# The last step of each layer on 448 columns a half instead of 512

**Trace summary.** How to read it: one execution, slowest core, us unless ns; L and a number is a source line. 1 busy time by engine, 2 the same in 40 slices (tenths; PEclk the granted TensorE clock), 3 DMA queues, 4 the chain that set the end, 5 groups by cost and what they waited for, 6 DMA issues and landing times.

```text
span 5349.0 us, 123803 instructions
## 1 busy us (share of the span) xinstructions
PE 5190.8 (97%) x45328; PEld 2959.8 (55%) x45328; DVE 3236.0 (60%) x5517; ACT 1894.8 (35%) x3586; POOL 2768.8 (52%) x2166
## 2 busy tenths in 40 slices
PE   6999999999999999999999999999999999999999
PEld 4464564745647456474564745647456474554745
DVE  5575655656556565565655656566565655656556
ACT  2242332424324243242432424324243342433424
POOL 3826628265381753817438174381744717347183
PEclk9999999999999999999999999999999999999999
DMA  4022140221402214032140321403123130231403
GB/s 108 14 70 52 26 103 13 70 52 26 105 10 70 52 26 105 13 74 46 32 99 13 76 43 35 96 14 88 30 48 83 22 94 16 61 70 26 101 5 72
DMA packets 599836, 288.95 MB, mean 54 GB/s; under 512 B 567920, under 2 KB 572528, under 8 KB 599280
## 3 DMA queue, kind: packets, MB, share of 16 engines
q1 hardware_dynamic: 599280, 281.17, 22.9%
HBM read 128.53 MB, written 100.66 MB: 43 GB/s over the span
## 4 chain that ended last, share of the span: by engine, by line
PE 96%; DVE 2%; issue 1%; ACT 1%; DMA 0%; POOL 0%; SPq 0%; DVEq 0%; ACTq 0%; POOLq 0%
PE bank L518 58%; PE bank L494 6%; PE bank L703 6%; PE bank L509 4%; PE bank L632 4%; PE bank L638 4%; PE bank L717 3%; PE bank L715 3%; PE bank L692 3%; PE bank L511 2%; DVE S L803 1%; DVE S L801 1%; ACT O L759 0%; DMA T<-x 0%; DVE S L307 0%
## 5 line engine op out<-in xcount | busy, mean ns | idle before, releaser
L518 PE MATMUL bank<-S,M 64*64 64x512 f32 (+1 forms) x15552 | 1830.7, 555 | 59.3 <-DVE S L803 26.7
L518 PE MATMUL bank<-O,M 64*64 64x512 f32 (+1 forms) x15552 | 1827.1, 556 | 1.6
L801 DVE SCALAR_TENSOR_TENSOR S<-bank,prm,S 128x512 f32<-128x512 f32 x1152 | 858.1, 745 | 1356.3 <-PE bank L518 1356.3
L759 ACT ACTIVATE O<-bank,prm 128x512 f32<-128x512 f32 (+1 forms) x1296 | 803.3, 650 | 2307.8 <-PE bank L518 2270.3
L518 PEld LDWEIGHTS bank<-S,M 64*64 64x64 f32 x15552 | 735.9, 133 | 1029.2 <-issue 1005.3
L518 PEld LDWEIGHTS bank<-O,M 64*64 64x64 f32 x15552 | 740.0, 133 | 828.2 <-issue 809.4
L445 POOL TENSOR_SCALAR S<-S,prm 128x1024 f32<-128x1024 f32 (+1 forms) x432 | 1131.8, 2620 | 0.1
L803 DVE SCALAR_TENSOR_TENSOR S<-bank,prm,S 128x512 f32<-128x512 f32 x1152 | 864.9, 751 | 40.5
L441 POOL TENSOR_TENSOR mark<-const 1x1 f32<-1x1 f32 x432 | 79.9, 185 | 1266.0 <-PE bank L518 1266.0
L448 POOL TENSOR_SCALAR S<-S,prm 128x512 f32<-128x512 f32 x384 | 596.6, 1554 | 0.0
L415 POOL TENSOR_TENSOR w_in<-w_in,const 128x768 f32<-128x768 f32 x16 | 23.5, 1467 | 1084.7 <-DMA par_in<-par 1084.7
(11 more groups left out here) (64 smaller groups left out, 4661.9 us busy)
## 6 DMA issues: line engine op xcount, KB each, us to landing
T<-x SPq DMA_DIRECT2D x68, 768.0 KB, 8.3
T<-x SPq DMA_DIRECT2D x34, 1536.0 KB, 14.2
ring_own<-S SPq DMA_DIRECT2D x384, 128.0 KB, 2.4
out<-ring_own SPq DMA_DIRECT2D x256, 192.0 KB, 3.4
out<-O SPq DMA_DIRECT2D x240, 192.0 KB, 3.0
w_in<-w SPq DMA_DIRECT2D x48, 384.0 KB, 3.0
out<-O SPq DMA_DIRECT2D x16, 144.0 KB, 2.2
hw_in<-hw SPq DMA_DIRECT2D x16, 96.0 KB, 2.4
```

The lines of the kernel that those rows point to most:

```text
L518: return mm(o[c * NB:(c + 1) * NB, 0:n], m[r * NB:(r + 1) * NB, col:col + NB], v[r * NB:(r + 1) * NB], start=start, stop=stop)
L759: act.activation(O1[s % 2][0:rows, t, 0:n], mix_bank(t)[0:rows, 0:n], ACT.Relu, bias=bias).then_inc(o1_ready, 1)
L801: dve.scalar_tensor_tensor(v, y, q[0:rows, hi:hi + 1], v, ALU.max, ALU.add).then_inc(upper_added, 1)
```

**Starting point.**

| | before |
|---|---|
| median of 3 runs | 5351.1 us (5350.59 to 5351.61) |
| profiled execution | 5351.2 us, span 5349.0 us |
| PE (TensorE matmul) busy | 5190.8 us, 97% |
| DVE (VectorE) busy | 3236.0 us, 60% |
| POOL (GpSimd) busy | 2768.8 us, 52% |
| ACT (ScalarE) busy | 1894.8 us, 35% |
| granted TensorE clock, mean | 0.999 |
| DMA | mean 54 GB/s |

**Task.**

```python
xs = jnp.fft.rfft2(xf32, axes=(1, 2)).reshape(B, H, Wm, NUM_HEADS, BLOCK)   # H = 128, Wm = 65
...
o1r = relu(einsum(xr, w1[0]) - einsum(xi, w1[1]) + b1[0])
o1i = relu(einsum(xi, w1[0]) + einsum(xr, w1[1]) + b1[1])
o2r = einsum(o1r, w2[0]) - einsum(o1i, w2[1]) + b2[0]
o2i = einsum(o1i, w2[0]) + einsum(o1r, w2[1]) + b2[1]
...
out = jnp.fft.irfft2(softshrink(o2r) + 1j * softshrink(o2i), s=(H, W), axes=(1, 2)) + bias
...
Xh = f.real - f.imag                                   # layer 3, with f = fft2(x)
o2 = einsum(relu(einsum(Xh, w1[0]) + b1[0]), w2[0]) + b2[0]
```

**Change tried.** In the last plain step of each layer (position 58) the seven positions are cut into two halves of 448 columns, which is three and a half positions each; all other steps stay at 512. Part A's halves lie back to back in S. Part B's tile of that step stays 512 columns wide: the lower half takes its columns 0 to 447, the upper half columns 64 to 511 (`LAG` is 64), so that its slots hold positions 58 to 61 and 61 to 64. Matmuls of that step, the Hartley layer's too, run on 448 columns; ReLU, bias and shrinking do so for part A and stay at 512 for part B. The forward transform of the upper half makes three positions instead of four. In the inverse transform, the turned tile of part B is copied with four copies instead of two, and this tile is moved from the end of its eight tiles to their start, which gives it to VectorE instead of ScalarE.

```diff
 EDGES = len(GROUPS) // 2
 GROUPS[EDGES:EDGES] = [(0, 1)]
+COLS = [min(2 * n, KW - p) * HALF for p, n in GROUPS]
+LAG = [n * P - cols for (_, n), cols in zip(GROUPS, COLS)]
 N_G = len(GROUPS)
...
 PLAIN = [g for g in range(N_G) if g != EDGES]
-T_TILES = [(g, t) for g in PLAIN for t in range(2)] + [(EDGES, 0)] + [(g, 2) for g in PLAIN]
+T_TILES = [(g, t) for g in PLAIN for t in range(2)] + [(EDGES, 0)] + [(g, 2) for g in PLAIN[-1:] + PLAIN[:-1]]
 T_EDGE = T_TILES.index((EDGES, 0))
 T_BANKS = (0, 1, 2, 7, 3, 4, 5)
...
+        def both(g):
+            at = GROUPS[g][0] * P
+            return St[:, at:at + 2 * COLS[g]]
+
         def lower(g):
-            p, n = GROUPS[g]
-            return SA[:, p:p + n, :]
+            return both(g)[:, 0:COLS[g]]
 
         def upper(g):
-            p, n = GROUPS[g]
-            return SA[:, p + n:p + 2 * n, :]
+            return both(g)[:, COLS[g]:2 * COLS[g]]
 
         def part_b(g):
-            return SB[:, slots_b(g):slots_b(g) + GROUPS[g][1], :]
+            at = (SLOTS + slots_b(g)) * P
+            return St[:, at:at + GROUPS[g][1] * P]
 
         def take_b(copy, j, e):
             g, i = b_tile(j)
-            o = (lower(g), upper(g), part_b(g))[i]
-            n = o.shape[1] * P
-            copy(o.rearrange("p k s -> p (k s)"), b_bank(j)[:, 0:n]).then_inc(b_taken[e], 1)
+            p, n = GROUPS[g]
+            o = (St[:, p * P:(p + n) * P], St[:, (p + n) * P:min(p + 2 * n, KW) * P], part_b(g))[i]
+            copy(o, b_bank(j)[:, 0:o.shape[1]]).then_inc(b_taken[e], 1)
...
                 if p + 2 * n <= KW:
                     last = copy(ZT[:, P - CB:CB, im:im + 2 * n].rearrange("p c (h s) -> p c h s", h=2), part)
                 else:
-                    copy(ZT[:, P - CB:CB, im:im + n], part[:, :, 0, :])
-                    last = copy(ZT[:, P - CB:CB, im + n:im + 2 * n - 1], part[:, :, 1, 0:n - 1])
+
+                    copy(ZT[:, P - CB:CB, im:im + n - 1], part[:, :, 0, 0:n - 1])
+                    copy(ZT[0:HALF, P - CB:CB, im + n - 1], part[0:HALF, :, 0, n - 1])
+                    copy(ZT[HALF:P, P - CB:CB, im + n - 1], part[HALF:P, :, 1, 0])
+                    last = copy(ZT[:, P - CB:CB, im + n:im + 2 * n - 1], part[:, :, 1, 1:n])
             last.then_inc(t_taken[e], 1)
...
-                    im, b = diff[i % DIFFS], part_b(i)
-                    sp.dma_start(im[0:P - CB, 0:2 * n, :], SA[CB:P, p:p + 2 * n, :]).then_inc(im_moved[i % DIFFS], 16)
-                    sp.dma_start(im[P - CB:CB, 0:n, :], b[0:NB]).then_inc(im_moved[i % DIFFS], 16)
-                    sp.dma_start(im[P - CB:CB, n:2 * n, :], b[NB:P]).then_inc(im_moved[i % DIFFS], 16)
+                    im, b, cols = diff[i % DIFFS], part_b(i), COLS[i]
+                    sp.dma_start(im[0:P - CB, 0:2 * cols], both(i)[CB:P]).then_inc(im_moved[i % DIFFS], 16)
+                    sp.dma_start(im[P - CB:CB, 0:cols], b[0:NB, 0:cols]).then_inc(im_moved[i % DIFFS], 16)
+                    sp.dma_start(im[P - CB:CB, cols:2 * cols], b[NB:P, LAG[i]:LAG[i] + cols]).then_inc(im_moved[i % DIFFS], 16)
...
-                v = SA[:, p:p + 2 * n, :]
+                v = both(g)
...
-                v = diff[i % DIFFS][:, 0:2 * n, :]
-                pool.tensor_tensor(v, SA[0:CB, p:p + 2 * n, :], v, ALU.subtract).then_inc(diff_ready, 1)
+                v = diff[i % DIFFS][:, 0:2 * COLS[i]]
+                pool.tensor_tensor(v, both(i)[0:CB], v, ALU.subtract).then_inc(diff_ready, 1)
...
-                    for i in range(n):
+                    for i in range(min(n, KW - p - n) if t == 1 else n):
                         o = b_bank(j)[:, i * P:(i + 1) * P]
-                        k_upper = min(p + n + i, KW - 1)
                         if t < 2:
-                            last = mm(o, T[:, (p + i, k_upper)[t], 0:P], mat["dft_h"], start=True, stop=True)
+                            last = mm(o, T[:, p + t * n + i, 0:P], mat["dft_h"], start=True, stop=True)
                         else:
+
                             mm(o[0:NB], T[:, p + i, P:], mat["dft_h"], start=True, stop=True)
-                            last = mm(o[NB:P], T[:, k_upper, P:], mat["dft_h"], start=True, stop=True)
+                            last = mm(o[NB:P], T[:, min(p + n, KW - n) + i, P:], mat["dft_h"], start=True, stop=True)
                     last.then_inc(b_done, 1)
...
             def quad(o, r, c, m, col, v, start=False, stop=False):
 
-                n = v.shape[-1] * (v.shape[1] if len(v.shape) == 3 else 1)
-                return mm(o[c * NB:(c + 1) * NB, 0:n], m[r * NB:(r + 1) * NB, col:col + NB], v[r * NB:(r + 1) * NB],
+                return mm(o[c * NB:(c + 1) * NB], m[r * NB:(r + 1) * NB, col:col + NB], v[r * NB:(r + 1) * NB],
                           start=start, stop=stop)
+
+            def of_b(g, v, p):
+
+                return v[:, p * LAG[g]:p * LAG[g] + COLS[g]]
...
                 g, m, swap = s % N_G, M[s // N_G % 2][:, 0, :], s % 2
-                va, vb = (lower(g), upper(g)), part_b(g)
+                va, vb = (lower(g), upper(g)), [of_b(g, part_b(g), p) for p in range(2)]
+                oa, ob = [mix_bank(p)[:, 0:COLS[g]] for p in range(2)], [of_b(g, mix_bank(2), p) for p in range(2)]
                 n0 = 3 * s + 3 * max(0, s - 1)
                 for c in range(2):
                     r = p = c ^ swap
-                    quad(mix_bank(p), r, c, m, W_AA + NB * c, va[p], start=True)
-                    last = quad(mix_bank(2), 1 - r, c, m, W_AB, va[p], start=True)
+                    quad(oa[p], r, c, m, W_AA + NB * c, va[p], start=True)
+                    last = quad(ob[p], 1 - r, c, m, W_AB, va[p], start=True)
                 last.then_inc(round_done, 1)
                 for c in range(2):
                     r = p = c ^ swap
-                    quad(mix_bank(p), r, c, m, W_BA + NB * c, vb)
-                    last = quad(mix_bank(1 - p), 1 - r, c, m, W_AA + NB * c, va[1 - p], start=True)
+                    quad(oa[p], r, c, m, W_BA + NB * c, vb[r])
+                    last = quad(oa[1 - p], 1 - r, c, m, W_AA + NB * c, va[1 - p], start=True)
                 last.then_inc(round_done, 1)
                 wait_for_round(u, n0 + 1)
                 for c in range(2):
                     r = p = c ^ swap
-                    quad(mix_bank(2), r, c, m, W_AB, va[p])
-                    last = quad(mix_bank(1 - p), 1 - r, c, m, W_BA + NB * c, vb)
+                    quad(ob[p], r, c, m, W_AB, va[p])
+                    last = quad(oa[1 - p], 1 - r, c, m, W_BA + NB * c, vb[1 - r])
                 last.then_inc(round_done, 1)
                 wait_for_round(u, n0 + 2)
                 for c in range(2):
                     r = p = c ^ swap
-                    quad(mix_bank(p), 1 - r, c, m, W_AA + NB * c, va[p], stop=True)
-                    last = quad(mix_bank(2), r, c, m, W_BB, vb, stop=True)
+                    quad(oa[p], 1 - r, c, m, W_AA + NB * c, va[p], stop=True)
+                    last = quad(ob[p], r, c, m, W_BB, vb[r], stop=True)
...
             def mlp_rounds(u, s):
-                m, swap, n = M[s // N_G % 2][:, 1, :], s % 2, first_tile(s)
-                cols = GROUPS[s % N_G][1] * P
-                va, vb = [O1[s % 2][:, i, 0:cols] for i in range(2)], O1[s % 2][:, 2, 0:cols]
+                g, m, swap, n = s % N_G, M[s // N_G % 2][:, 1, :], s % 2, first_tile(s)
+                va = [O1[s % 2][:, i, 0:COLS[g]] for i in range(2)]
+
+                vb = [of_b(g, O1[s % 2][:, 2, :], r ^ swap) for r in range(2)]
+                oa, ob = [mlp_bank(n + p)[:, 0:COLS[g]] for p in range(2)], [of_b(g, mlp_bank(n + 2), p) for p in range(2)]
                 n0 = 3 * min(s + 2, N_COMPLEX) + 3 * s
                 for c in range(2):
                     r = c ^ swap
-                    quad(mlp_bank(n + 2), r, c, m, W_BB, vb, start=True)
-                    last = quad(mlp_bank(n + c), 1 - r, c, m, W_AA + NB * c, va[c], start=True)
+                    quad(ob[c], r, c, m, W_BB, vb[r], start=True)
+                    last = quad(oa[c], 1 - r, c, m, W_AA + NB * c, va[c], start=True)
                 last.then_inc(round_done, 1)
                 wait_for_round(u, n0 + 1)
                 for c in range(2):
                     r = c ^ swap
-                    quad(mlp_bank(n + 2), r, c, m, W_AB, va[c])
-                    last = quad(mlp_bank(n + 1 - c), 1 - r, c, m, W_BA + NB * c, vb)
+                    quad(ob[c], r, c, m, W_AB, va[c])
+                    last = quad(oa[1 - c], 1 - r, c, m, W_BA + NB * c, vb[1 - r])
...
             def hartley_mix(s):
-                g = s % N_G
-                n = GROUPS[g][1]
+                g, cols = s % N_G, COLS[s % N_G]
                 for i in range(2):
-                    mm(mix_bank(i)[0:CB, 0:n * P], HM[0:CB, HM_1], diff[g % DIFFS][:, i * n:(i + 1) * n, :], start=True,
+                    mm(mix_bank(i)[0:CB, 0:cols], HM[0:CB, HM_1], diff[g % DIFFS][:, i * cols:(i + 1) * cols], start=True,
```

(49 more changed lines are left out.)

**Predicted.** TensorE was taken to bound the kernel where the change acts. Savings of 46 us (complex steps), 7 us (Hartley) and 4 us (forward transform) made 57 us; forecast 5295 us, with 5286 to 5309 us holding it 8 times in 10.

**Outcome.** The edit saved 0.99% of the run time.

| | before | after |
|---|---|---|
| median | 5351.12 us (5350.59 to 5351.61, 4 runs) | 5298.05 us (5297.73 to 5298.27, 4 runs) |
| ratio, 95% interval | | 0.9901 [0.9884, 0.9918] |
| span of the profiled execution | 5349.0 us | 5295.9 us |
| PE busy | 5190.8 us | 5137.3 us |
| PEld (weight load) busy | 2959.8 us | 3199.9 us |

The kernel became 53.1 us faster, 1.0%. The page after shows the same picture as before: the busy times and the chain that ended last.

A forecast was written before the change was run, and what follows sets the result against it.

The forecast's parts named there:

- What bounds the kernel: Where the change acts: TensorE is 96% of the chain of waits, 58% on complex-step quadrant matmuls; other engines wait for it.
- That columns set the pace, not the number of matmuls: TensorE's matmuls: 128-column records take 40 ns each, 512-column ones 107 ns, so pace follows columns, not issue.
- One eighth of a step, 0.965 us, for 48 steps: Last step of the three complex layers, 16 units: 64 of 512 columns fewer saves an eighth of 7.72 us, 46 us total.
- Hartley and forward terms: Hartley step saves an eighth, 0.43 us, 16 times: 7 us; forward transform loses two records of 0.114 us, 16 times: 4 us.
- Copies in the inverse transform: Two more small copies per unit at part B's turned tile, now on VectorE: TensorE should not wait, charged nothing.
- The way to end slower, part B's halves at an offset of 64 columns no longer overlapping: Part B's quadrants: six pairs a step each lose about 0.75 us, 170 us over 48 steps: 5510 us; slower by over 0.2%: 0.02.
- The allowance of a few us for new waits: At the Hartley layer or edge step, some saved time could come back as new waits, a few us.

**Why the prediction was right in direction and size, and where its sum was too large.**

The measured 5298.05 us lies 3 us above the predicted 5295 us and inside its range of 5286 to 5309 us.

**What bounds the kernel: right.** The prediction took TensorE to be the limit wherever the change acts, and the other engines' shorter work to be worth nothing. With TensorE's columns in the last step of each complex layer narrowed alone, and every other engine, transfer and tile as before, the kernel took 5308.7 us, 43 us less. So the main cause of the 53 us is that TensorE's quadrant matmuls in those steps work on 448 columns instead of 512. The rest are the Hartley layer's columns (0.43 us forecast for each of the 16 units) and the position left out of the forward transform (0.23 us); the traces show them together as 0.66 us a unit. No run changed them alone.

**That columns set the pace, not the number of matmuls: right.** The prediction argued from 128-column matmuls that pass in 40 ns each, where a 512-column one takes 107 ns of a step. In the changed kernel four 448-column records come every 0.38 us, where four 512-column ones came every 0.43 us. That is seven eighths as near as the rows tell, with no fixed part to be seen between these two widths. The 128-column rows were weaker ground than the prediction took them for: 40 ns is more than a quarter of 107 ns, 27 ns, and a fixed part of 18 ns a record would fit both numbers and leave 11 ns instead of 13 ns for 64 columns. The pace at 448 columns decides against it.

**One eighth of a step, 0.965 us, for 48 steps: this step of the prediction failed.** A step saved 0.85 us. (In a step, `mix` are the 18 matmuls with the first matrix, `mlp` the 18 with the second.) The prediction took an eighth of a step's whole time, as if its 36 matmuls stood in rounds of their own (a round being four matmuls side by side, one on each quadrant of the array). They don't. 32 of them fill eight rounds. The other four run in two rounds that they share with the step before and the step after, whose 512-column matmuls are on the other two quadrants. Such a shared round lasted as long as its longest matmuls. Two runs show it. With the last step's matmuls in these rounds put back to 512 columns the kernel took 5298.8 us, no more than 0.3 us above a kernel with the changed kernel's TensorE work that ran beside it. With the last step's matmuls left at 448 and the neighbouring steps' matmuls in these rounds cut to 448 columns as well it took 5289.1 us, 9 us less, where 5 such rounds a unit (two in layers 0 and 1 each, one in layer 2) x 16 units x 0.107 us make 8.6 us. So the term is eight own rounds of 0.107 us. Only the `mlp` of the last complex step, whose first two matmuls run without a neighbour, saved five rounds, 0.53 us. The complex terms are then 3 x 0.43 + 2 x 0.43 + 0.53 = 2.68 us a unit or 43 us, instead of 46 us.

The Trainium skill, "TensorEngine Tiling (Array Packing)", Key Properties, says that tiles of the array operate independently and load and multiply in parallel. The trace agrees as far as it tells: behind a shared round the weight loads, which had come in fours, come in pairs about 0.1 us apart, as if two quadrants ran ahead of the other two. But running ahead was no gain in time. In both shared rounds of a step the same two quadrants carry the short matmuls, and the step ends with the other two, which got only the eight own rounds shorter. That account is argued and not shown: which quadrants are short is read from the kernel's text (they alternate with the parity of the step), and a kernel in which the two shared rounds of a step differ in it was not tried. Whether it would get the last 0.1 us a step stays open.

**Hartley and forward terms: right.** 0.43 us and 0.23 us a unit were forecast, 0.66 us was measured, of which the forward transform's row shows 0.23 us (15.01 us with 132 records before, 14.78 us with 130 after). The Hartley layer's matmuls are 96 rows by 96 columns and don't run in quadrants beside another step's, so there the eighth came in full.

**Copies in the inverse transform: right that they cost nothing.** The change copies the turned tile of part B with four copies instead of two and moves it to VectorE. With the tile back at its old place, on ScalarE, the kernel took 5298.5 us, which is the same.

**The way to end slower, part B's halves at an offset of 64 columns no longer overlapping: did not happen.** The kernel with TensorE's columns alone narrowed, in which all matmuls start at column 0, saved the same 0.43 us in each `mix` and each `mlp` as the one with it.

**The allowance of a few us for new waits: hardly needed.** TensorE's waits for VectorE and ScalarE at the steps' matmuls were 29.2 + 24.3 + 6.4 = 59.9 us after, and 26.7 + 26.4 + 6.0 = 59.1 us before.

**What to carry to other kernels.**

When matmuls run side by side on parts of the array, price a change by rounds: take the longest matmul of each set that runs together, and ask which sets mix work of different steps. A cut that reached only one partner of a set was worth nothing in this kernel, where the same quadrants were the short ones each time. To see which rounds moved, use the starts of the engine that drains each step as a clock: the distances before and after place a saving to within 0.01 us, where busy sums only give a total.

**What was not expected of the hardware.**

Quadrants that fell out of step at the last step of a layer stayed so for several steps of full width, up to the step with the edge positions (128 columns) in the middle of the next layer. Behind it the loads come in fours again, as in the kernel before (rows of the unit whose layer 0 has its last step at 801):

```profile
832.87 0.62 PEld L525 LDWEIGHTS bank<-O,M 64*64 64x64 f32 x8 [0.24 <-issue]
...
848.94 0.18 PEld L525 LDWEIGHTS bank<-S,M 64*64 64x64 f32 x4 [0.25 <-issue]
849.37 0.18 PEld L525 LDWEIGHTS bank<-S,M 64*64 64x64 f32 x4 [0.25 <-issue]
```

So no lead lasted from one layer's last step to the next one's. PEld busy rose from 2959.8 to 3199.9 us while the kernel became faster and made 32 loads fewer (45296 instead of 45328). With equal widths in the shared rounds, all at 512 or all at 448, it was 2950.6 and 2953.0 us; with TensorE's columns in the last complex steps narrowed alone it was 3208.3 us. Nearly all of the 240 us are the same loads, 133 ns each before and 132 ns after, that no longer lie on top of each other in fours:

```profile
L525 PEld LDWEIGHTS bank<-O,M 64*64 64x64 f32 x15552 | 854.7, 132 | 690.4 <-issue 577.1
L525 PEld LDWEIGHTS bank<-S,M 64*64 64x64 f32 x15552 | 849.3, 132 | 882.3 <-issue 771.2
```

Before, these two groups had 740.0 and 735.9 us. The Trainium skill, "Perfetto Trace Analysis", Identifying the Most-Contended Engine, takes LDWEIGHTS busy %, the summed time of the loads over the window, as a good measure of how close TensorE is to its limit. PEld busy is another number, as it counts loads that lie on top of each other once. Summed, the loads of the two groups are about 2 x 15552 x 133 ns = 4137 us before and 2 x 15552 x 132 ns = 4106 us after, 77.3% and 77.5% of the span, while PEld busy rose from 55% to 60% of it. So the summed share hardly moved, and the busy share rose only because loads lie side by side instead of together: of two kernels 0.2% apart in time (5298 and 5289 us) the slower has the higher busy share, 60% against 56%.
